# Recurrent scan and distance attention: FFN steps, output projection and two small VectorE operations are placed elsewhere

**Profiler page.** How to read it: one execution, slowest core, us unless ns; L and a number is a source line. 1 busy time by engine, 2 the same in 40 slices (tenths; PEclk the granted TensorE clock), 3 DMA queues, 4 the chain that set the end, 5 groups by cost and what they waited for, 6 DMA issues and landing times. The chain is left out here.

```text
span 4700.7 us, 59114 instructions
## 1 busy us (share of the span) xinstructions
PE 3620.1 (77%) x16938; PEld 1859.6 (40%) x16938; DVE 3390.2 (72%) x5150; ACT 2289.5 (49%) x2703; POOL 1809.3 (38%) x1111
## 2 busy tenths in 40 slices
PE   7747777777776997876889997699968966666665
PEld 3312222222222775654534443499965511111111
DVE  6747667766776887764677775587666678888885
ACT  5745544454444223542456664122215567777775
POOL 0147767776776210002200000000043356666765
PEclk9877888878888998986889998799989967777777
DMA  3342122211221334754732331211033432223321
GB/s 112 117 183 77 52 89 109 109 65 45 107 86 36 104 107 133 175 132 130 234 84 71 71 71 48 81 45 45 27 126 108 143 102 86 93 87 92 89 86 59
DMA packets 291827, 448.77 MB, mean 95 GB/s; under 512 B 40183, under 2 KB 237432, under 8 KB 273262
## 3 DMA queue, kind: packets, MB, share of 16 engines
q1 hardware_dynamic: 241286, 389.33, 26.0%
q10 hardware_dynamic: 50408, 57.97, 4.7%
HBM read 314.06 MB, written 132.94 MB: 95 GB/s over the span
## 5 line engine op out<-in xcount | busy, mean ns | idle before, releaser
L1008 PE MATMUL mamba_psum<-mamba_hc,mamba_ident 128*128 128x512 f32 x1024 | 663.2, 771 | 355.0 <-DVE mamba_hc L916 351.7
L3280 POOL TENSOR_TENSOR distance_dist<-distance_dist,distance_least_all 128x2048 f32<-128x2048 f32 x128 | 584.6, 4597 | 290.3 <-DMA distance_least_all<-distance_least_rows 267.1
L854 POOL TENSOR_TENSOR mamba_drive<-mamba_u,mamba_b_all 128x512 f32<-128x512 f32 x512 | 635.9, 1267 | 41.0 <-DVE mamba_psum L944 26.4
L944 DVE TENSOR_TENSOR_SCAN mamba_psum<-mamba_psum,mamba_drive 128x512 f32<-128x512 f32 x344 | 408.6, 1218 | 222.4 <-ACT mamba_psum L902 189.6
L1008 PEld LDWEIGHTS mamba_psum<-mamba_hc,mamba_ident 128*128 128x128 f32 x1024 | 206.5, 231 | 785.1 <-DVE mamba_hc L916 547.2
L902 ACT ACTIVATE mamba_psum<-mamba_dt,mamba_a_neg 128x512 f32<-128x512 f32 x512 | 333.8, 682 | 294.8 <-DVE mamba_hc L916 293.8
L2319 DVE TENSOR_REDUCE causal_row_max<-causal_psum 128x1 f32<-128x512 f32 x512 | 332.7, 683 | 111.6 <-PE causal_psum L2375 101.3
L3431 PE MATMUL distance_psum<-distance_shared_k_stacks,distance_shared_q_stacks 102*128 102x512 bf16 x512 | 214.0, 514 | 172.5 <-DVE distance_least L3370 110.3
L845 POOL TENSOR_TENSOR mamba_hc<-mamba_h,mamba_c_all 128x512 f32<-128x512 f32 x168 | 212.9, 1267 | 277.5 <-DVE mamba_h L944 270.4
L3370 DVE TENSOR_REDUCE distance_least<-distance_psum 128x2 f32<-128x1024 f32 x256 | 294.6, 1214 | 20.6 <-PE distance_psum L3431 20.4
L2278 ACT ACTIVATE causal_probs<-causal_psum 128x1024 f32<-128x1024 f32 x256 | 252.3, 1022 | 116.3 <-PE causal_psum L2398 114.1
(11 more groups left out here) (454 smaller groups left out, 8602.5 us busy)
## 6 DMA issues: line engine op xcount, KB each, us to landing
mamba_b_all<-bc SPq DMA_DIRECT2D x32, 1024.0 KB, 4.6
mamba_c_all<-bc SPq DMA_DIRECT2D x32, 1024.0 KB, 9.5
distance_least_all<-distance_least_rows SPq DMA_DIRECT2D x32, 1024.0 KB, 4.6
expert_weights_w<-L_ffn_w SPq DMA_DIRECT2D x16, 1024.0 KB
z<-mamba_in_z SPq DMA_DIRECT2D x8, 1024.0 KB
xc<-mamba_in_xc SPq DMA_DIRECT2D x8, 1024.0 KB, 4.1
dt<-mamba_in_dt SPq DMA_DIRECT2D x8, 1024.0 KB, 4.3
mamba_dt<-dt SPq DMA_DIRECT2D x8, 1024.0 KB, 4.8
```

The source lines that it names most:

```text
L854: pool.tensor_tensor(drive[:, n % RING], u[:, m % 2], b_all[:, s], ALU.mult).then_inc(drive_ready, 1)
L944: dve.tensor_tensor_scan(out, bank, drive[:, n % RING], 0.0, ALU.mult, ALU.add).then_inc(h_ready, 1)
L1008: pe.matmul(ps[:, Y_BANK + m % 2], ident[:, :], hc[:, n % RING], start=(s == 0), stop=(s == DS - 1)).then_inc(y_summed, 1)
L3280: pool.tensor_tensor(dist[:, g % 2, kt], dist[:, g % 2, kt], least_all[:, g % 2], ALU.subtract).then_inc(shifted, 1)
```

**Old kernel.**

| | us |
|---|---|
| Time, median of 3 runs (lowest, highest) | 4683.28 (4670.07, 4691.19) |
| The profiled execution's own time, and its span | 4702.8, 4700.7 |
| Scan stage: first decay to last output product | 306.6 to 1508.3 |
| Distance stage: first to last clamp of minima (32 groups) | 3782.0 to 4633.8 |
| TensorE, VectorE, ScalarE, GpSimd busy, whole span | 3620.1, 3390.2, 2289.5, 1809.3 |
| L3373 (clamp of minima), shortest / median / longest | 0.174 / 3.861 / 4.452 |
| L308 (scaling) in the distance stage, the same three | 0.691 / 2.355 / 5.028 |
| L308 in the chunk and causal stages, the same three | 0.691 / 0.692 / 0.693 |

**Computes.**

```python
# layer 0: selective scan (d_inner 512, 16 states), beside it a low-rank FFN
h = dA * h + dt_i[..., None] * B_i[:, None, :] * x_i[..., None]     # dA = exp(dt * A)
y = jnp.einsum('bds,bs->bd', h, C_i)
y = y + xc * D
y = y * jax.nn.silu(z)
s = y @ W_out
P = x @ U1; H = gelu(P @ V1 + b1); Q = H @ U2; g = silu(Q @ V2 + b2)
x = x + s * g

# layer 3: attention by distances, 16 heads of 16
d2 = jnp.maximum(q2[..., :, None] + k2[..., None, :] - 2.0 * qk, 1e-12)
attn = jax.nn.softmax(-jnp.sqrt(d2), axis=-1)
out = jnp.einsum('bhij,bhjd->bhid', attn, v)
```

**Patch.** In the scan, step n of a batch changes places as follows: hidden matmul f from 15 + 4f to 17 + 4f, its GELU on ScalarE from 17 + 4f to 23 + 4f, the sum over it from 19 + 4f to 22 + 4f, the copy of q from 51 to 56, the last FFN matmuls from 54 to 55, SiLU from 57 to 61. The output projection of the batch before stood in two blocks of 8 matmuls at steps 7 and 8 and takes 2 matmuls at each of the steps 6 to 13 (2 * TT = 8 steps); its two gating steps go from 9 and 10 to 13 and 17. In the distance stage ScalarE clamps the minima (ReLU of x - 1e-12, then the root of that + 1e-12) in place of VectorE, and the reciprocals of the sums are written into the PSUM bank that was just turned, so TensorE waits for the scaling, not for the turn, before it writes that bank again.

```diff
--- before.py
+++ after.py
@@ -307,6 +307,19 @@
         dve.wait_ge(self.inverted, n + 1)
         dve.tensor_tensor(self.scaled[:, :].rearrange("p (c e) -> p c e", e=QUAD), blocks,
                           self.den_inv[:, :].unsqueeze(2).broadcast_to([P, T // QUAD, QUAD]), ALU.mult).then_inc(self.scaled_ready, 1)
+
+    def scale_in(self, dve, n, bank):
+
+        dve.wait_ge(self.out_turned, n + 2)
+        blocks = self.turned[:, :].rearrange("p (c e) -> p c e", e=QUAD)
+        den_inv = bank[:, 0:T // QUAD]
+        dve.reciprocal(den_inv, blocks[:, :, HD]).then_inc(self.inverted, 1)
+        dve.wait_ge(self.inverted, n + 1)
+        dve.tensor_tensor(self.scaled[:, :].rearrange("p (c e) -> p c e", e=QUAD), blocks,
+                          den_inv.unsqueeze(2).broadcast_to([P, T // QUAD, QUAD]), ALU.mult).then_inc(self.scaled_ready, 1)
+
+    def bank_scaled(self, pe, n):
+        wait_past(pe, self.scaled_ready, n)
 
     def turn_back(self, dve, n, g):
         dve.wait_ge(self.scaled_ready, n + 1)
@@ -666,6 +679,7 @@
 POOL_HC = STEPS // EVERY
 DVE_HC = STEPS - POOL_HC
 Y_BANK, DECAY_BANK = 2, 4
+PROJ_STEP, GATE_STEPS, HID_STEP = 6, (13, 17), 17
 
 
 def alternate(eng, batch):
@@ -878,12 +892,12 @@
                     act.activation(hidden[:, f % 2], ps[:, 0], ACT.Gelu_apprx_tanh, bias=b1[:, f:f + 1]).then_inc(hid_ready, 1)
 
                 def ffn(n, b, slot):
-                    if 17 <= n < 17 + 4 * FT0 and (n - 17) % 4 == 0:
-                        gelu(b, (n - 17) // 4)
-                    if n == 51:
+                    if HID_STEP + 6 <= n < HID_STEP + 6 + 4 * FT0 and (n - HID_STEP - 6) % 4 == 0:
+                        gelu(b, (n - HID_STEP - 6) // 4)
+                    if n == 56:
                         act.wait_ge(q_summed, b * FT0 + FT0)
                         act.copy(q1[0:R0, :], ps[0:R0, 1]).then_inc(q_copied, 1)
-                    if n == 57:
+                    if n == 61:
                         act.wait_ge(ffn_done, b + 1)
                         act.activation(gate[:, :, :].rearrange("p (j i) d -> p j (i d)", j=2), ps[:, 0:2], ACT.Silu).then_inc(gate_ready, 1)
 
@@ -952,17 +966,19 @@
                         combine(b, slot, MT - 1)
                     if n == 4:
                         gated(b, slot, MT - 1)
-                    if n in (9, 10):
-                        half = halves(TT)[n - 9]
-                        bank = ps[:, n - 9].rearrange("p (i d) -> p i d", d=D)
-                        dve.wait_ge(s_done, b * 2 + n - 8)
+                    if n in GATE_STEPS:
+                        j = GATE_STEPS.index(n)
+                        half = halves(TT)[j]
+                        bank = ps[:, j].rearrange("p (i d) -> p i d", d=D)
+                        dve.wait_ge(s_done, b * 2 + j + 1)
                         dve.wait_ge(gate_ready, b + 1)
                         dve.tensor_tensor(bank, gate[:, half, :], bank, ALU.mult).then_inc(s_gated, 1)
-                    if n in (10, 11):
-                        half = halves(TT)[n - 10]
-                        dve.wait_ge(s_gated, b * 2 + n - 9)
+                    if n - 1 in GATE_STEPS:
+                        j = GATE_STEPS.index(n - 1)
+                        half = halves(TT)[j]
+                        dve.wait_ge(s_gated, b * 2 + j + 1)
                         dve.wait_ge(xo_loaded, b * DMA + DMA)
-                        dve.tensor_tensor(xo[:, half, :], xo[:, half, :], ps[:, n - 10].rearrange("p (i d) -> p i d", d=D),
+                        dve.tensor_tensor(xo[:, half, :], xo[:, half, :], ps[:, j].rearrange("p (i d) -> p i d", d=D),
                                           ALU.add).then_inc(xo_ready, 1)
 
                 beside_scan(dve, scan, nothing, finish, nothing)
@@ -986,11 +1002,11 @@
                     pe.matmul(ps[0:R0, 1], u2[:, f], hidden[:, f % 2], start=(f == 0), stop=(f == FT0 - 1)).then_inc(q_summed, 1)
 
                 def ffn(n, b, slot):
-                    if 15 <= n < 15 + 4 * FT0 and (n - 15) % 4 == 0:
-                        hid(b, (n - 15) // 4)
-                    if 19 <= n < 19 + 4 * FT0 and (n - 19) % 4 == 0:
-                        sum_q(b, (n - 19) // 4)
-                    if n == 54:
+                    if HID_STEP <= n < HID_STEP + 4 * FT0 and (n - HID_STEP) % 4 == 0:
+                        hid(b, (n - HID_STEP) // 4)
+                    if HID_STEP + 5 <= n < HID_STEP + 5 + 4 * FT0 and (n - HID_STEP - 5) % 4 == 0:
+                        sum_q(b, (n - HID_STEP - 5) // 4)
+                    if n == 55:
                         pe.wait_ge(q_copied, b + 1)
                         for i in range(TT):
                             last = pe.matmul(ps[:, i // 2, i % 2 * D:(i % 2 + 1) * D], q1[:, i * P:(i + 1) * P], v2b[:, :],
@@ -1008,16 +1024,16 @@
                     pe.matmul(ps[:, Y_BANK + m % 2], ident[:, :], hc[:, n % RING], start=(s == 0), stop=(s == DS - 1)).then_inc(y_summed, 1)
 
                 def finish(n, b, slot):
-                    if n in (7, 8):
-                        j = n - 7
-                        pe.wait_ge(y_gated, b * MT + MT)
-                        if j == 0:
+                    if PROJ_STEP <= n < PROJ_STEP + 2 * TT:
+                        i, half = divmod(n - PROJ_STEP, 2)
+                        if half == 0 and i == 0:
+                            pe.wait_ge(y_gated, b * MT + MT)
                             pe.wait_ge(gate_ready, b + 1)
-                        for i in (2 * j, 2 * j + 1):
-                            for m in range(MT):
-                                last = pe.matmul(ps[:, j, i % 2 * D:(i % 2 + 1) * D], z[:, slot, m, i * P:(i + 1) * P],
-                                                 w_out[:, m], start=(m == 0), stop=(m == MT - 1))
-                        last.then_inc(s_done, 1)
+                        for m in (2 * half, 2 * half + 1):
+                            last = pe.matmul(ps[:, i // 2, i % 2 * D:(i % 2 + 1) * D], z[:, slot, m, i * P:(i + 1) * P],
+                                             w_out[:, m], start=(m == 0), stop=(m == MT - 1))
+                        if half == 1 and i % 2 == 1:
+                            last.then_inc(s_done, 1)
 
                 beside_scan(pe, scan, ffn, finish, nothing)
 
@@ -3321,8 +3337,10 @@
                     if mid is not None:
                         b, g = mid
                         n = b * NG + g
+                        act.wait_ge(a_min, n * UNITS + UNITS + 1)
+                        act.activation(least[:, g % 2], least[:, g % 2], ACT.Relu, bias=minus_floor[:, 0:1]).then_inc(least_clamped, 1)
                         act.wait_ge(least_clamped, n + 1)
-                        act.activation(least[:, g % 2], least[:, g % 2], ACT.Sqrt).then_inc(least_ready, 1)
+                        act.activation(least[:, g % 2], least[:, g % 2], ACT.Sqrt, bias=floor[:, 0:1]).then_inc(least_ready, 1)
                     if mid is not None:
                         for u in range(ACT_UNITS):
                             act.wait_ge(s_done, n * UNITS + u + 1)
@@ -3369,8 +3387,6 @@
                             dve.wait_ge(least_turned, n + 1)
                         dve.tensor_reduce(least[:, g % 2, h * TT + 2 * j:h * TT + 2 * j + 2], ps[:, pair(UNITS + u)], op=ALU.min,
                                           axis=AX.X).then_inc(a_min, 1)
-                    dve.wait_ge(a_min, n * UNITS + UNITS + 1)
-                    dve.tensor_scalar(least[:, g % 2], least[:, g % 2], D2_MIN, None, ALU.max).then_inc(least_clamped, 1)
 
                 def add_bias(b, j):
                     dve.wait_ge(proj_done, b * 4 + 2 * j + 2)
@@ -3396,7 +3412,7 @@
                         b, g = before
                         dve.wait_ge(pv_done, (b * NG + g) * TT + 3 * TT)
                         context.turn(dve, ps[:, 6])
-                        context.scale(dve, b * NG + g)
+                        context.scale_in(dve, b * NG + g, ps[:, 6])
                     if first is not None:
                         minima(*first)
                     if before is not None:
@@ -3461,7 +3477,7 @@
                     n = b * NG + g
                     if kt == 0:
                         pe.wait_ge(v_loaded[g], (b + 1) * DMA)
-                        context.bank_free(pe, n)
+                        context.bank_scaled(pe, n)
                     pe.wait_ge(p_ready, n * TT + kt + 1)
                     for h in range(GH):
                         last = pe.matmul(ps[h * QUAD:(h + 1) * QUAD, 6], v[:, g, kt, h * QUAD:(h + 1) * QUAD],
```

**After the run.** Change in run time: -9.3%.

The changed kernel takes 4244.74 us (median; 4231.33 to 4249.77) against 4679.31 us for the kernel before in the same runs: a ratio of 0.9066, 95% interval 0.9034 to 0.9097. Forecast were 4385 us, 4310 to 4480: the direction was right, the gain was half again as large as forecast.

The account below looks back on a forecast made before the run. The prediction took the scan as a nearly even race with TensorE limiting near tiles 17 to 48, and ScalarE close behind in the distance stage. 4683 - 175 - 135 = 4373 us; likeliest 4385, range 4310 to 4480.

Parts of the forecast that it names:

- The main cause: Scan: hidden matmul issued two tiles ahead of its GELU, ScalarE running four ahead, so ScalarE stands 246.5 us before GELUs.
- The step that failed: Scan: of 367 us VectorE idle, about half comes back, since TensorE becomes the limit near tiles 17 to 48.
- 175: Scan stage: forecast saving in us, 22 us in each of 8 batches.
- The term that was too large: Scan: TensorE at 771 ns a pass, two passes for every tile.
- GpSimd's 878 us: Scan: GpSimd's busy time of 1,210 us, in a nearly even race with TensorE 883 and VectorE 849.
- The projection blocks: Scan: 44.7 us of VectorE's idle time is the block of output projections, now cut into eight small pieces.
- a forecast of 135: Distance stage: saving of 135 us, three quarters of 184 us removed.
- The reason given: Distance stage: VectorE's clamp takes 3785 ns and scaling 2647 ns; the long ones lie beside GpSimd's subtractions.
- the use of PSUM: Distance stage: scaling reads its factor from PSUM, like the scan's gating product, 697 ns while GpSimd was busy.
- 184 us of VectorE time: Distance stage: VectorE time removed from clamp and scaling, which took 121.1 + 84.7 us in all.
- The discount: Distance stage: only three quarters of 184 us counted, since ScalarE's own work, about 21 us a group, comes close behind.
- The feared way to a slower kernel: Scan: TensorE falls behind in tiles 6 to 21, distance stage bound by ScalarE: about 4730 us; chance of slower 0.02.

**Why the prediction was right about the direction and the places, and wrong about the size.**

**The main cause: ScalarE waited in the scan for a matmul that TensorE could not have issued yet.** In the scan all engines walk one list of steps, a step for each tile. ScalarE, which makes the decays, runs four tiles ahead of VectorE (the ring of decays), and each GELU on it stood two tiles behind the hidden matmul that it reads. TensorE comes to that matmul only behind the y matmul of the tile before, and it waits there for VectorE's product (351.7 us in all). So ScalarE waited 246.5 us before 64 GELUs, then reloaded the exponential's table, and VectorE ran out of decays. The prediction named this, and it was right: with the GELU put back to two tiles behind in the changed kernel, and nothing else, the kernel took 4465.6 us in place of 4244.7, 221 us or half of the whole gain, and the wait was back at 234.4 us. With four tiles it took 4242.2 us, no worse than with six. The loss is gone where the distance equals the lead; a distance of three was not tried.

**The step that failed: "about half" of the idle time comes back, because TensorE becomes the limit near tiles 17 to 48.** The scan stage lost 294 us, not 175. VectorE's 367 us of idle time before its scans and its gating product (222.4 + 99.8 + 44.7) shrank to 74 (42.0 + 25.9 + 5.9); four fifths came back. The term that was too large is the time of a pass of TensorE over a tile's y matmul, 0.771 us, and it was too large twice. First, 0.771 us is how long one record lasted, and the records overlap: 1024 of them kept TensorE busy for 663.2 us, 0.648 us each. By 0.771 us, and as long records for the hidden and summing matmuls, four tiles take TensorE 9.1 us, against 6.7 us of VectorE; by busy time they take 4 x 1.30 + 1.32 + 1.30 = 7.8 us. Second, that was at a mean granted clock of 0.84, and the clock rose with the change to 0.96: the same passes took 557.8 us (0.545 each), and the four tiles 4 x 1.09 + 1.13 + 1.09 = 6.6 us, no more than VectorE's. In the trace VectorE and GpSimd do not wait for the y matmuls before their products. The hidden and summing matmuls, before and after:

```profile
L982 PE MATMUL mamba_psum<-mamba_low,mamba_v 64*128 64x512 f32 x128 | 84.3, 743 | 0.0
L986 PE MATMUL mamba_psum<-mamba_hidden,mamba_u 128*64 128x512 f32 x128 | 83.5, 740 | 0.0
...
L998 PE MATMUL mamba_psum<-mamba_low,mamba_v 64*128 64x512 f32 x128 | 72.2, 644 | 0.0
L1002 PE MATMUL mamba_psum<-mamba_hidden,mamba_u 128*64 128x512 f32 x128 | 69.6, 626 | 0.0
```

The clock follows the waits: putting the GELU wait back alone took the stage's clock from 0.96 to 0.88 and TensorE's busy time from 742 to 829 us. The two levels of this clock are 1.2 and 2.4 GHz, and the mean of a stretch says how it was shared between them. The Trainium skill says in "TensorE: Matmul & The Clock Gate", Part 1: "the default state is throttled, and activity releases the throttle". The trace agrees, 0.84 with the waits and 0.96 without.

**What limits the scan now is GpSimd, as far as the trace shows**: it is busy for 872.5 of the stage's 907.5 us, its drives waited 17.4 us in all, and VectorE's scans wait 51 us for them. No run made GpSimd faster, and VectorE, busy for 848.5 us, is close behind. The forecast had named GpSimd's 878 us, which is the same at either clock of TensorE (872.5 after), and put the end of the stage about 150 us above it; it ended 35 us above GpSimd's busy time.

**The projection blocks** were forecast inside the 175 us, as VectorE's 44.7 us of waiting. With the two blocks, and the gating right behind them, put back alone the kernel took 4280.0 us, 35 us more, and the wait was 44.7 us again. This step held.

**About 38 us of the scan's gain belong to neither** (294 - 221 - 35). The prediction missed two more waits of the same kind: before the copy of q (20.7 us) and before SiLU (19.0 us) ScalarE waited for TensorE too, and both waits are gone in the changed kernel, whose steps place the copy and SiLU six steps behind their matmuls, where they stood four and three behind. The rows before and after:

```profile
L888 ACT ACTIVATE mamba_gate<-mamba_psum 128x1024 f32<-128x1024 f32 x8 | 8.2, 1023 | 19.0 <-PE mamba_psum L996 19.0
L885 ACT COPY mamba_q<-mamba_psum 64x512 f32<-64x512 f32 x8 | 4.6, 578 | 20.7 <-PE mamba_psum L986 20.7
...
L902 ACT ACTIVATE mamba_gate<-mamba_psum 128x1024 f32<-128x1024 f32 x8 | 8.2, 1024 | 0.1
...
L899 ACT COPY mamba_q<-mamba_psum 64x512 f32<-64x512 f32 x8 | 4.6, 573 | 0.0
```

The sizes fit, but no run moved those two alone, so this is argued and not shown.

**The distance stage was sized well: 152 us, with the drain at the end 164, for a forecast of 135.** The reason given was that a clamp of 128x16 numbers takes 3.8 us, and the scaling 2.6 us, because they wait beside GpSimd's subtractions. The trace of the kernel before shows it at 31 of the 32 clamps; one clamp and the subtraction beside it in its timeline:

```profile
3871.71 8.97 POOL L3280 TENSOR_TENSOR distance_dist<-distance_dist,distance_least_all 128x2048 f32<-128x2048 f32 x2
...
3877.11 3.60 DVE L3373 TENSOR_SCALAR distance_least<-distance_least 128x16 f32<-128x16 f32 x1
...
3880.74 0.22 ACT L3325 ACTIVATE distance_least<-distance_least 128x16 f32<-128x16 f32 x1 [7.28 <-DVE distance_least L3373]
```

GpSimd's second instruction ends at 3880.68, the clamp at 3880.71, and ScalarE, which needs the clamped minima, starts at 3880.74. Of the 32 clamps 31 met a running subtraction, and all 31 ended within 0.07 us of the end of a GpSimd instruction; the one that did not took 0.17 us. The Trainium skill states the rule in "SBUF — State Buffer", section "Who interferes with whom": VectorE and GpSimd share one pair of SBUF ports, and a VectorE operation that needs it, as a tensor_scalar within SBUF can or one with both inputs in SBUF does, stands still until the other is through, while one with a single SBUF input outside the two-port modes does not. The runs agree: with the factor in PSUM the scaling took 0.69 us in all 32 groups, 19 of them with GpSimd running; with the factor in SBUF it took 0.69 us with GpSimd idle and 2.23 to 4.74 us with it running. The prediction had taken the use of PSUM from the scan's gating product, 697 ns on average; GpSimd was running beside 7 of its 16. In one point the runs depart from "until the other is through": a clamp can stand still through several GpSimd instructions, as the last section shows.

**The parts of this gain do not add up.** The stage with the drain behind it took, in the four traces:

| clamp | factor of the scaling | us |
|---|---|---|
| VectorE | SBUF (the kernel before) | 918.7 |
| VectorE | PSUM | 840.7 |
| ScalarE | SBUF | 782.0 |
| ScalarE | PSUM (the changed kernel) | 754.9 |

The factor in PSUM saved 78 us while the clamp was on VectorE and 27 us once it was gone; the clamp's move saved 137 us with the factor in SBUF and 86 us with it in PSUM. The two together are 164 us. The first step, with the clamp still on VectorE, gave back VectorE's time one for one: the scaling fell from 84.7 to 22.0 us and the clamp from 121.1 to 106.8, 77 us in all. After that the trade was worse: the clamp's 106.8 us of VectorE brought 86. One reason that the factor alone counts for little in the changed kernel is in the trace of the run that puts it back: the shorter group has the scaling start with GpSimd idle in 17 of 32 groups, and its mean is 1.8 us and not 2.6. In device time the clamp back on VectorE alone cost 65 us, and the factor back in SBUF alone 22.5 us by the times and 8 us by the ratios, which is within their intervals.

The prediction counted 184 us of VectorE time as removed, which the rows confirm (121.1 + 84.7 - 22.0), and took three quarters of it; the measured share is 152 to 164 us. The discount was a guess: its reason, that ScalarE's work comes close behind, was not tested. ScalarE is now the busiest engine of the stage, 624.7 of 710 us. Its ReLU and root took 0.31 us each, where the root alone had taken 0.22.

**The feared way to a slower kernel did not come about.** The prediction named the risk that TensorE falls behind in tiles 6 to 21 of a batch, where pieces of the projection and the first hidden matmuls meet, and holds up the ring of products. VectorE waited 5.9 us for the projection in the whole stage and 0.3 us before its products.

**What to carry to other kernels.**

When engines walk one list of steps with different leads, put a consumer on the engine that leads at least as many steps behind its producer, on the engine that lags, as the lead is long. Here the lead was four steps, the depth of the ring: at a distance of two steps the wait cost 221 us, at four nothing. Don't take a TensorE duration from a stage full of waits as the floor of that stage without them: divide busy time by count (0.648 us here, where one record lasted 0.771), look at the granted clock beside it, and compare all engines' busy times. The stage ended 35 us above the largest of them that does not depend on TensorE's clock, GpSimd's 872.5 us. When a tiny VectorE operation has a mean of microseconds and a shortest of 0.17 us, look whether it ends with GpSimd's instructions; if so, try it on ScalarE, or one operand in PSUM.

**What the runs showed of the hardware that was not expected.**

A VectorE operation held up by GpSimd does not always get in at the next end of a GpSimd instruction. With subtractions of 2.36 us back to back, 6 of 32 clamps lasted 11.95 to 14.73 us, through several of them, while the others that met a subtraction went in at its end; with subtractions of 4.53 us one of 32 lasted 9.99 us. All seven long ones ended only when GpSimd had run out of work: its next instruction came 10.4 to 10.9 us later. Shorter pieces on GpSimd more than halved the median wait (3.80 to 1.63 us) and left the mean (3.34 and 3.51 us), and the kernel's time, where they were. What decides between the two was not tried.
